# A two-layer graph kernel: layer 1's table rows made inside layer 0's loop, blocks ranked by edge count, fewer chunks fetched row by row

## The chip, the cores and the metric

One core of one Trainium2 chip. The metric is the time of one execution on the device in microseconds (us); less is better. TensorE (PE) multiplies, its weight loads are listed as PEld; VectorE (DVE), ScalarE (ACT) and GpSimd (POOL) do the other arithmetic; SyncE (SP) only issues transfers. ACT and POOL issue transfers too.

## What is computed

There are N = 3750 nodes with D = 256 features, E = 120,000 edges sorted by their destination, 8 types of edge, and 4 heads in layer 0. Each layer starts with a layernorm and a relu of x and adds its result to x.

```python
h = relu(layernorm(x))
feat_all = einsum('ni,rhid->rnhd', h, conv_weights)
e  = leaky_relu(el[src] + er[dst])
alpha = exp(e - segment_max(e, dst)) / segment_sum(...)
x = x + segment_sum(alpha * feat_all[type, src], dst) + h_bias0

h = relu(layernorm(x))
h_all = einsum('ni,rio->nro', h, W)
agg = segment_sum(h_all[src, type], dst)
x = x + layernorm(gelu(agg + h @ loop_w + h_bias1 + h)) * gamma + beta
```

The destinations are drawn unevenly: of the 30 blocks of 128 nodes the first is the target of some 22,000 edges, most of the others of two to five thousand.

## The kernel before

**Tables in memory.** For each layer the product of all nodes with the weights of all 8 types is stored as a table, one row for each node and type: `tab0` with 260 numbers a row (256 features and 4 attention terms), `tab1` with 256. The loop over edges then fetches, for each edge, the row of its source and type. Edges go in chunks of 128. A chunk is fetched in one of two ways: by one indirect transfer of POOL (line 880, called a gather below), or by 128 transfers of one row each, issued by SP or ACT after a load of 16 keys at a time into registers (lines 526 and 531; line 507 in layer 0).

**Stage A (to 257 us)** makes `tab0`, and on DVE counts the edges of each block and works out which edges each chunk holds (`edge_counts`, `units_first`).

**Stage B, layer 0's loop (257 to 1958 us)** has 32 groups of 32 chunks (4 in the first). Two chunks of one block make a pair. Within a group PE makes the attention scores (line 1986), selects those of each edge's type (line 2002), turns them over (the transpose of line 2037) and multiplies one-hot matrices with the fetched rows (`late`, line 1934, four instructions a pair); DVE makes the one-hot matrices (line 1377), the types (line 1368), the segment softmax (`attend`, from line 1403), scales the rows (line 1387) and adds the pairs into ACC (line 1359); ACT makes comparisons (lines 1752 and 1754) and stages terms (line 1766), then the exponentials (lines 1786 and 1788). The buffers hold two groups of rows. POOL waits, before each eighth chunk, for PE's pair that frees its place. PE's order at the turn of a group is written out by hand. These lines end the iteration of g; the next one begins with the transpose of line 2037 and then takes up `late` of group g from its fifth pair:

```python
                late(g, 3, 4)
                if g + 1 < NG:
                    select(g + 1)
```

In seven of the groups chunk 31 is fetched row by row by SP (`row_loads0`, line 507).

**Stage C (1958 to 2134 us)** makes `tab1`, block by block: DVE finishes layer 0's sums (`finish`, lines 1542 to 1555, and the scale of the norm, lines 939 to 943), ACT takes the root (line 1666) and the relu (line 1675), PE flips the block (lines 1868 and 1869), DVE and ACT split it into an upper part and a remainder, and PE makes three products of parts in fp32r (line 1877, 24 instructions of 512 columns a block). ACT and DVE move the results (lines 1695 and 1001), SP stores 1 MB a block. X stays on the chip.

**Stage D, layer 1's loop (2134 to 4080 us)** has 967 chunks: POOL gathers 929 of them, SP fetches 21 row by row and ACT 17, into three buffers each. PE sums each pair with one-hot matrices (line 1934), DVE adds (line 1359). The product with `loop_w` is made here as well, a block in a group, again in split parts (lines 2085, 2086, 1877, and DVE's lines 1594 to 1603).

**Stage E (to the end)** does the gelu, the layernorm and the last sums, and stores the output with 8 transfers of SP (lines 776 to 784).

Of the kernel before, what the change touches and what calls it, by code (L numbers as in the profile page):

```python
# [7 lines left out]
NB = 30  # L8
# [3 lines left out]
G = 32  # L12
# [8 lines left out]
BY_SP = [43 * j + 57 for j in range(21)]  # L21
BY_ACT = [51 * j + 80 for j in range(17)]
# [5 lines left out]
CW = 424  # L28
# [10 lines left out]
TURN = 22  # L39
# [6 lines left out]
def program(nc, x, src, dst, et, w0, al, ar, hb0, basis, comp, loopw, hb1, gam, bet, out):  # L46
    tab0 = nc.dram_tensor("tab0", [NB * 128 * NREL, ROW0], F32).ap()
    tab1 = nc.dram_tensor("tab1", [NB * 128 * NREL, D], F32).ap()
    bytes0, bytes1 = (t.rearrange("(o r) f -> o (r f)", o=1).bitcast(U8) for t in (tab0, tab1))
    w1d = [nc.dram_tensor(f"w1d{i}", [128, 2, 2304], F32).ap() for i in range(2)]  # L50
# [11 lines left out]
    with ctx:  # L62
# [12 lines left out]
        acc_at = nc.sbuf_base  # L75
        ACC = sb("ACC", [128, NB * ROW0])
        zx_at = nc.sbuf_base
        ZX = sb("ZX", [128, (2 * G + 2) * ROW0 + 4])[:, 4:(2 * G + 2) * ROW0 + 4]
        z_at = zx_at + 4 * ROW0 + 16
        Z = ZX[:, ROW0:(2 * G + 1) * ROW0]  # L80
        FE = Z.rearrange("p (s k f) -> p s k f", s=2, f=ROW0)
        STF = Z[:, 0:2 * NREL * ROW0].rearrange("p (s n) -> p s n", s=2)
        ST = [Z[:, a:a + 2 * NREL * ROW0].rearrange("p (s r f) -> p s r f", s=2, f=ROW0) for a in (0, G * ROW0)]
# [14 lines left out]
        H1 = OHZ[:, 6144:6912].rearrange("p (s f) -> p s f", s=3)  # L98
# [17 lines left out]
        ROWKEY0 = over("rowkey0", [128, KT * 128], I32, rows_at)  # L116
        wel = over("wel", [128, 2, 64], F32, z_at + 2 * G * ROW0 * 4)
        weh = over("weh", [128, 2, 64], FR, z_at + 2 * G * ROW0 * 4 + 512)
        wex = sb("wex", [128, 2, 64], FR)

        WH = (over("wh0", [128, 2, WIDE], FR, acc_at), over("wh1", [128, 2, 2048], FR, z_at + 4 * 4160))
        WX = (over("wx0", [128, 2, WIDE], FR, z_at + 4 * z0 + 32768), over("wx1", [128, 2, 2048], FR, z_at))
        WL = (over("wlh", [128, 2, 256], FR, td_at), over("wlx", [128, 2, 256], FR, td_at + 2048))
        HX = (over("hx0", [128, 2, 2, 256], FR, acc_at + 8 * WIDE), over("hx1", [128, 2, 2, 256], FR, z_at + 4 * 12480))
# [12 lines left out]
        HM = (H0, OHZ[:, 5632:6144].rearrange("p (s f) -> p s f", s=2))  # L137
# [11 lines left out]
        bse = sb("bse", [128, NB])  # L149
        t830 = sb("t830", [128, KT, NB])  # L150
        bk = sb("bk", [128, KT])
# [3 lines left out]
        bkc = sb("bkc", [128, KT])  # L155
        bkt = sb("bkt", [KT, 128])
# [3 lines left out]
        erm_at = nc.sbuf_base  # L160
        ERM = sb("ERM", [128, 1024])
        HXL = over("hxl", [128, 2, 256], FR, erm_at + 2048)
        TLB = ERM[:, 0:512].bitcast(BF16).rearrange("p (t e) -> p t e", e=128)
        TYB = ERM[:, 512:1024].bitcast(BF16).rearrange("p (t e) -> p t e", e=128)
        LW = [ERM[:, 512 * i:512 * i + 512].rearrange("p (c o) -> p c o", c=2) for i in range(2)]
# [5 lines left out]
        end61, base61, blk61 = (E61[:, KT * ENT + ENT * i:KT * ENT + ENT * i + ENT] for i in range(3))  # L171
# [160 lines left out]
        s_tu, s_sc, s_ty, s_es, s_oh, s_pick, s_eg = (sem(f"s_{n}") for n in ("tu", "sc", "ty", "es", "oh", "pick", "eg"))  # L332
        s_e2, s_et, s_pk, s_row, s_rv, s_cf, s_cc = (sem(f"s_{n}") for n in ("e2", "et", "pk", "row", "rv", "cf", "cc"))
# [13 lines left out]
        d_lw, d_lws, s_lw, s_ws = (sem(f"{n}") for n in ("d_lw", "d_lws", "s_lw", "s_ws"))  # L347
# [10 lines left out]
        d_wj = [sem(f"d_wj{j}") for j in range(4)]  # L358
        d_out = sem("d_out")
        d_q = [sem(f"d_q{i}") for i in range(6)]  # L360
        d_r = [sem(f"d_r{i}") for i in range(4)]
# [18 lines left out]
        def hx_of(layer, b, i):  # L380

            return HXA[:, i, b, :] if layer == 0 and b < ND else HX[layer][:, i, b % 2, :]

        def product_no(layer, b, j):

            if layer == 0 and b < ND:
                return 4 * b + j + 1 if j < 4 else 4 * ND + b + 1
            return 5 * b + j + 1 if layer == 0 else 5 * NB + 4 * b + j + 1

        def last_product(layer, b):  # L390

            return product_no(layer, b, 4 if layer == 0 else 3)

        def h_of(layer, b):

            return H[:, b % 2, :] if layer == 0 else H1[:, b % 3, :]

        def reuses_hx(layer, b):

            return b > 1 and (layer == 1 or b >= ND + 2)  # L400
# [46 lines left out]
        def fetched(g):  # L447

            return GROUPS[g][1] - (direct0(g) is not None)

        def landed(layer, g, k):

            if layer == 0:
                return d_fe[g % 2][0], sum(16 * fetched(i) for i in range(g % 2, g + 1, 2))
            before = sum(16 * fetched(i) for i in range(g % 2, NG, 2)) if k == 0 else 0
            return d_fe[g % 2][k], before + sum(16 * (part(i, c) == k) for i in range(g % 2, g + 1, 2) for c in range(GROUPS1[i][1])
                                               if not direct(GROUPS1[i][0] + c))
# [15 lines left out]
        def direct0(g):  # L473

            return 31 if g > 3 and g % 4 == 2 else None

        def base0(g):

            return (-1 if g else 0, 32, 0, 32)[g % 4]

        def rows0(g):

            a, n = ROW0 * (base0(g) + 1), GROUPS[g][1]
            return ZX[:, a:a + n * ROW0].rearrange("p (k f) -> p k f", f=ROW0)

        def direct_sem(g):

            return d_r[g % 4]

        def direct_uses(g):  # L490

            return sum(direct0(i) is not None for i in range(g % 4, g + 1, 4))

        def row_loads0(e, engine, g, first, last):


            k = direct0(g)
            c = GROUPS[g][0] + k
            if g >= 4 and first == 0:
                e.wait_ge(s_pair, pair_no(g - 4, k // 2) + 1)  # L500
            for p in range(first, last, 16):
                at = nc.values_load_multi_w_load_instructions(
                    ROWKEY0[c % 128:c % 128 + 1, c // 128 * 128 + p:c // 128 * 128 + p + 16], engines=[engine],
                    min_val=0, max_val=4 * ROW0 * (NB * 128 * NREL - 1), skip_runtime_bounds_check_because=
                    "a key is 8 times a node plus a type, or one of the padding's below 30000, times the bytes of a row")[1]
                for r, v in enumerate(at):
                    e.dma_start(rows0(g)[p + r:p + r + 1, k, :].bitcast(U8), bytes0[:, bass.ds(v, 4 * ROW0)]).then_inc(direct_sem(g), 16)
# [10 lines left out]
        def row_loads(e, engine, by, i, first, last):  # L518
# [6 lines left out]
            for p in range(first, last, 16):  # L525
# [4 lines left out]
                for r, v in enumerate(at):  # L530
                    e.dma_start(QROWS[slot][p + r:p + r + 1, :].bitcast(U8), bytes1[:, bass.ds(v, 4 * D)]).then_inc(d_q[slot], 16)  # L531

# [49 lines left out]
        def stores(layer, b):  # L582

            return 16 * (NB // 2 * layer + b // 2 + 2 * layer * (b % 2))
# [8 lines left out]
        def _(sp):  # L593
# [13 lines left out]
            def load_behind(b):  # L607
# [7 lines left out]
                if b == 0:  # L615
                    sp.dma_start(LW[0], loopw.rearrange("(c p) o -> p c o", p=128)).then_inc(d_lw, 16)
# [5 lines left out]
                if b == 9:  # L622
                    sp.dma_start(X[0:TAIL, NB - 1, :], x[full:N, :]).then_inc(d_x[5], 16)
                    sp.wait_ge(s_lw, 1)
                    for i in range(2):
                        sp.dma_start(w1d[i][:, :, 2048:2304], LW[1 - i]).then_inc(d_lws, 16)
                if b in (24, 26):
                    c = (b - 24) // 2
                    sp.wait_ge(s_ws, c + 1)
                    for i, t in enumerate(((W0[:, 1, :], PRD), (BAS[:, :, :, :].rearrange("p c b o -> p (c b o)"), W0[:, 0, :]))[c]):  # L630
                        sp.dma_start(w1d[i][:, c, 0:2048], t).then_inc(d_w1, 16)

            for layer in range(2):
                to = (tab0, tab1)[layer].rearrange("(b p r) f -> b p r f", p=128, r=NREL)
                for b in range(NB):
                    i = NB * layer + b
                    if layer == 1 and b == ND:
                        sp.wait_ge(s_loc, 5)
                        for k in range(2):
                            sp.dma_start(WL[k].bitcast(F32), w1d[k][:, :, 2048:2304]).then_inc(d_wj[2 + k], 16)  # L640
                    if layer == 0 and b == ND - 1:
                        sp.wait_ge(s_fr, 8)
                        for c in range(2):
                            sp.dma_start(BAS[:, c, :, :], basis.rearrange("b (c p) o -> c p b o", p=128)[c]).then_inc(d_b, 16)
                    if layer == 0 and b == ND:
                        sp.wait_ge(s_tl, ND)
                        for k in range(ND):
                            sp.dma_start(to[k][:, :, D:ROW0], ELB[:, k, :].rearrange("p (r h) -> p r h", h=4)).then_inc(d_el, 16)

                    if b == NB - 1:  # L650
# [7 lines left out]
                        if layer == 0:  # L658
                            sp.wait_ge(s_tl, i + 1)
# [1485 lines left out]
```

## Time and profile before

| | us |
|---|---|
| median of 3 runs | 4132.62 |
| lowest and highest of these | 4114.75, 4134.07 |
| the profiled execution, its own time | 4122.99 |
| its span in the trace | 4121.3 |
| busy: PE, DVE, ACT, POOL | 1955.6, 1601.0, 592.0, 1999.7 |
| chain that ended last: SP's queue at line 531 | 25% of the span |
| the same: "issue" | 25% |

All times below are in the span of the profiled execution, from its start. "Issue" is time in which an engine waited for nothing that the profile shows. A number behind "x" is a count of instructions. SPq and ACTq are the instruction queues with which SP and ACT issue transfers.

### The profile page before, as it was taken

To read this page: it belongs to the slowest core of one execution; us is meant where nothing else is said; L and a number is where in the kernel's file an instruction comes from. 1 tells how busy PE (TensorE), PEld (TensorE's weight loads), DVE (VectorE), ACT (ScalarE), POOL (GpSimd) and SP (SyncE) were. 2 spreads that over 40 slices of the span, in tenths; PEclk is the share of its full clock that TensorE was granted. 3 is DMA by queue.
4 is the path that set the end of the run, shared out by engine and by line. 5 is a ranking of instruction groups with operands and counts; after the bars stand their busy time and mean duration, and the time that the engine had idled before them with its cause. 6 is when DMAs were issued, how large, how long until landed. Compare 5 with 4: busy or idle time off the path is not lost.

```text
span 4121.3 us, 38487 instructions
## 1 busy us (share of the span) xinstructions
PE 1955.6 (47%) x8319; PEld 1490.0 (36%) x8319; DVE 1601.0 (39%) x3360; ACT 592.0 (14%) x1181; POOL 1999.7 (49%) x2113
## 2 busy tenths in 40 slices
PE   8845555555555555556972323322223232223334
PEld 7834333333343433334861322222223232223223
DVE  6745554455555555555761212122112212111224
ACT  4432222212222112220530000000000000000003
POOL 6655555555555555554026534444434444444441
PEclk9966666666666666667985656666666666566667
DMA  8453333333333333332553222222212222222221
GB/s 238 168 192 111 95 111 105 104 110 110 106 107 104 106 100 94 109 110 88 172 169 92 76 57 67 70 68 68 66 52 62 68 70 67 62 62 60 66 71 48
DMA packets 181004, 397.58 MB, mean 96 GB/s; under 512 B 52106, under 2 KB 104386, under 8 KB 172448
## 3 DMA queue, kind: packets, MB, share of 16 engines
q0 software_dynamic: 93152, 255.66, 22.5%
q1 hardware_dynamic: 83264, 137.20, 9.8%
q10 hardware_dynamic: 4352, 2.24, 0.2%
q14 instruction: 169, 1.38, 0.1%
q8 instruction: 67, 1.10, 0.1%
HBM read 320.39 MB, written 74.55 MB: 96 GB/s over the span
## 4 chain that ended last, share of the span: by engine, by line
SPq 29%; issue 25%; PE 21%; DVE 11%; another core or an unknown queue 10%; ACT 1%; DVEq 1%; DMA 0%; ACTq 0%; POOL 0%; POOLq 0%
SPq L531 25%; PE PB L1934 11%; PE PB L1877 7%; SPq L526 4%; DVE ZX L1387 4%; DVE ACC L1359 2%; DVE OHZ L1377 2%; PE PB L2002 1%; DVE ERM L1368 1%; PE PB L1986 1%; DVEq L1335 1%; PE PB L2037 0%; DMA tab<-ZX 0%; ACT OHZ L1729 0%
## 5 line engine op out<-in xcount | busy, mean ns | idle before, releaser
L880 POOL DMA_INDIRECT ZX<-tab,KI x1918 | 1825.1, 952 | 1940.9 <-PE PB L1934 1008.2
L1934 PE MATMUL PB<-ZX,OHZ 128*128 128x260 f32 (+1 forms) x3850 | 1229.2, 469 | 963.7 <-issue 549.9
L1934 PEld LDWEIGHTS PB<-ZX,OHZ 128*128 128x128 f32 x3850 | 884.0, 238 | 1220.9 <-issue 665.7
L1359 DVE TENSOR_TENSOR ACC<-ACC,PB 128x260 f32 (+1 forms) x997 | 421.9, 423 | 2282.0 <-remote 1054.9
L1877 PE MATMUL PB<-wh,hx 128*128 128x512 f32 (+2 forms) x980 | 306.0, 384 | 14.9 <-issue 8.9
L1813 ACT ACTIVATE hxl<-ERM 128x256 fp32r<-128x256 f32 x30 | 12.5, 416 | 1908.7 <-DVE ERM L1594 973.7
L1387 DVE TENSOR_TENSOR ZX<-ZX,PB 128x2048 f32<-128x2048 f32 (+1 forms) x125 | 284.1, 2273 | 0.0
L1986 PE MATMUL PB<-OHZ,ERG 128*32 128x256 bf16 x1494 | 120.3, 338 | 190.4 <-issue 179.5
L1877 PEld LDWEIGHTS PB<-wh,hx 128*128 128x128 f32 x980 | 188.7, 193 | 37.3 <-issue 10.7
L1934 PE MATMUL PB<-qs,OHZ 128*128 128x256 f32 x42 | 23.8, 670 | 347.0 <-DMA qs<-tab 270.7
L2002 PE MATMUL PB<-pick,ERM 128*128 128x16 f32 (+1 forms) x504 | 113.3, 375 | 154.8 <-DVE ERM L1368 129.5
L1877 PE MATMUL PB<-wx,hx 128*128 128x512 f32 (+2 forms) x490 | 185.1, 378 | 0.0
L2002 PEld LDWEIGHTS PB<-pick,ERM 128*128 128x128 f32 (+1 forms) x504 | 109.9, 330 | 175.8 <-DVE ERM L1368 147.1
L1766 ACT ACTIVATE ERG<-ER 128x96 bf16 x498 | 89.6, 268 | 558.4 <-PE PB L1986 407.7
L1986 PEld LDWEIGHTS PB<-OHZ,ERG 128*32 128x32 bf16 x1494 | 60.7, 112 | 256.9 <-issue 243.4
L1752 ACT ACTIVATE OHZ<-OHZ,kid 128x4096 bf16<-128x4096 bf16 (+1 forms) x32 | 115.7, 3614 | 204.4 <-DMA OHZ<-dlt 104.0
L1934 PEld LDWEIGHTS PB<-qs,OHZ 128*128 128x128 f32 x42 | 12.4, 324 | 354.5 <-DMA qs<-tab 275.4
L1377 DVE TENSOR_TENSOR OHZ<-DL,PB 128x1024 f32<-128x1024 bf16 (+1 forms) x122 | 140.2, 1212 | 0.1
L1576 DVE TENSOR_TENSOR OHZ<-DL,PB 128x4096 f32<-128x4096 bf16 (+1 forms) x31 | 133.4, 4307 | 0.0
L2085 PE MATMUL PB<-IDX,ERM 128*128 128x128 f32 x30 | 12.4, 412 | 245.7 <-DVE ACC L1603 179.1
L1754 ACT ACTIVATE OHZ<-OHZ,ones 128x4096 bf16<-128x4096 bf16 (+1 forms) x32 | 115.7, 3614 | 1.1
L2085 PEld LDWEIGHTS PB<-IDX,ERM 128*128 128x128 f32 x30 | 5.2, 172 | 259.1 <-issue 259.1
(336 smaller groups left out, 1696.8 us busy)
## 6 DMA issues: line engine op xcount, KB each, us to landing
qs<-tab SPq DMA_DIRECT2D x2688, 1.0 KB
tab<-ZX SPq DMA_DIRECT2D x34, 1024.0 KB
qa<-tab ACTq DMA_DIRECT2D x2176, 1.0 KB
OHZ<-dlt SPq DMA_DIRECT2D x31, 1024.0 KB
ZX<-tab,KI POOLq DMA_INDIRECT x1918
tab<-ZX SPq DMA_DIRECT2D x24, 1040.0 KB
ZX<-tab SPq DMA_DIRECT2D x896, 1.0 KB
TD<-typ SPq DMA_DIRECT2D x31, 256.0 KB
```

The source lines that it names most:

```text
L526: at = nc.values_load_multi_w_load_instructions(ROWKEY[c % 128:c % 128 + 1, c // 128 * 128 + p:c // 128 * 128 + p + 16], engines=[engine], ...
L531: e.dma_start(QROWS[slot][p + r:p + r + 1, :].bitcast(U8), bytes1[:, bass.ds(v, 4 * D)]).then_inc(d_q[slot], 16)
L880: pool.indirect_dma_start(to, None, tab, at).then_inc(d_fe[g % 2][part(g, k) * layer], 16)
L1359: dv.tensor_tensor(a, a, bank(done + i)[:, 0:width], ALU.add).wait_op(*previous, "sem-ge").then_inc(*o.of(s_add))
L1377: dv.tensor_tensor(OH[:, 0, c:c + w, :], DL[:, k0 + c:k0 + c + w].unsqueeze(2).to_broadcast([128, w, 128]), (iob[:, :] if c and g == NG - ...
L1387: dv.tensor_tensor(f, f, weights.unsqueeze(3).to_broadcast([128, w, 4, HD]), ALU.mult).then_inc(*o.of(s_sr))
L1576: dv.tensor_tensor(OH[:, g % 2, 0:n, :], DL[:, k0:k0 + n].unsqueeze(2).to_broadcast([128, n, 128]), lanes.unsqueeze(1).to_broadcast([128, ...
L1752: ac.activation(d, d, ACT.Abs, bias=kid[:, 0:1], scale=-1.0).then_inc(*o.of())
L1877: last = pe.matmul(to, hx[:, 128 * c:128 * c + 128], parts[u](c), start=(i == 0 and c == 0 and u == 0), stop=(i == 1 and c == 1))
L1934: last = pe.matmul(p, OH[:, slot, k + i, :], rows_, start=(i == 0), stop=(i == n - 1))
L1986: last = pe.matmul(PB[2 + half][32 * a:32 * a + 32, 256 * (m % 2):256 * (m % 2) + 256], ERG[:, q, 32 * i:32 * i + 32], DLB[:, g % 2, 2 * q ...
L2002: last = pe.matmul(to, ERM[0:32 * parts, 128 * j:128 * j + 128], pick[0:32 * parts, 0:4 * parts].rearrange("p (a h) -> p a h", h=4), start ...
```

## The change

**Ranks.** Each block gets a rank by its number of edges, least first (`ranks`, new; block 29, the short one, stays last). Edges are taken in order of rank, so the large block comes near the end and block of rank r is always complete by the end of group r + 4. This adds some 20 small operations to DVE's count in stage A.

**Table rows of layer 1.** From group 4 on, each group of layer 0's loop also makes one block of `tab1`: DVE finishes block r after its one-hot matrices, ACT does the root, the relu and six copies, PE makes 4 quarters of 512 columns, the product with `loop_w` and the residual, in plain fp32 and with nothing split, and then the flip of the next block, all behind `select(g + 1)`. SP loads and stores x of a block and stores a quarter at a time, reading the block's number from a table into a register. Weights and buffers lie where X lay; X is written to memory (`xn`) and read back with 6 transfers before layer 1. After the loop the last three blocks are left.

**Rows.** Layer 0 fetches no chunk row by row; layer 1 fetches 11 by SP and 9 by ACT. The split products and the work for `loop_w` in layer 1's loop go. The output is stored with 30 transfers, each after a load of the block's number.

```diff
-BY_SP = [43 * j + 57 for j in range(21)]
-BY_ACT = [51 * j + 80 for j in range(17)]
+BY_SP = [88 * j + 84 for j in range(11)]
+BY_ACT = [90 * j + 150 for j in range(9)]
...
+        def finished_in(g):
+
+            return g - 4
...
-                    for ahead, first, last in ((3, 0, 48), (2, 48, 96), (1, 96, 128)):
-                        if g + ahead < NG and direct0(g + ahead) is not None:
-                            row_loads0(sp, SYE, g + ahead, first, last)
...
+                r = finished_in(g)
+                if 0 <= r and g < NG - 1:
+                    store_block(r)
+                    if r:
+                        store_table(r - 1)
+                    load_block(r + 2)
...
+            for b in range(0, NB, 5):
+                sp.dma_start(X[:, b:b + 5, :], xn[b:b + 5].rearrange("b p f -> p b f")).then_inc(d_back, 16)
...
+            for b in range(NB):
+                t = block_rows(sp, SYE, b, out)
...
+                sp.dma_start(t, X[0:t.shape[0], b, :]).then_inc(d_out, 16)
...
+                if finished_in(g) >= 0:
+                    finish(finished_in(g))
...
+                r = finished_in(g - 1)
+                if r > 0:
+                    move_quarter(r - 1, 0)
+                    move_quarter(r - 1, 1)
+                if r >= 0:
+                    normed(r)
+                if r > 0:
+                    move_quarter(r - 1, 2)
+                    move_quarter(r - 1, 3)
+                    move_own(r - 1)
+                if r >= 0:
+                    move_flipped(r)
                 ac.wait_ge(s_z, g + 1)
                 ac.activation(fe, fz, ACT.Exp).then_inc(*o.of(s_fx))
...
+            def block_products(r):
+
+
+                pe.wait_ge(s_ht, r + 1)
...
+                for j in range(4):
+                    if j > 1:
+                        pe.wait_ge(s_ev, moved(r, j - 2))
+                    for c in range(2):
+                        last = pe.matmul(quarter_bank(j)[:, :], HT[:, c, :], W1[:, c, 512 * j:512 * j + 512], start=(c == 0), stop=(c == 1))
+                    last.then_inc(s_mm, 1)
+                pe.wait_ge(s_ev, moved(r, 2))
+                pe.matmul(PB[2][:, 0:D], ones[0:1, :], HB1[:, :], start=True, stop=False)
+                for c in range(2):
+                    pe.matmul(PB[2][:, 0:D], HT[:, c, :], LWS[:, c, :], start=False, stop=False)
+                for c in range(2):
+                    last = pe.matmul(PB[2][:, 128 * c:128 * c + 128], HT[:, c, :], ident[:, :], start=False, stop=(c == 1))
+                last.then_inc(s_mm, 1)
...
                 if g + 1 < NG:
                     select(g + 1)
+                r = finished_in(g)
+                if r > 0:
+                    block_products(r - 1)
+                if r >= 0 and g + 1 < NG:
+                    flip_block(r)
             late(NG - 1, 4, 16)
...
-            for b in range(NB):
-                columns(1, b, 0)
-                columns(1, b, 1)
-                if b + 1 < NB:
-                    flip(1, b + 1)
-                columns(1, b, 2)
-                columns(1, b, 3)
...
+            for r in range(finished_in(NG - 1), NB):
+                flip_block(r)
+                block_products(r)
...
-                    if u - units_of(g)[0] == 3 and g < NB:
-                        own_flip(g)
-                    if u - units_of(g)[0] == 11 and g < NB:
-                        own_product(g)
```

## Rows read from the trace of the kernel before

**Rows 1.** Stages B to E: us, busy of PE PEld DVE ACT POOL, clock, DMA, GB/s.
```profile
257.00:1958.00 1701.00, 936.47 (x4312) 658.05 (x4313) 879.76 (x1771) 337.97 (x630) 939.95 (x991) 0.66 0.37 105
1958.00:2134.00 176.00, 172.28 (x778) 141.22 (x777) 135.11 (x410) 90.84 (x180) 1.04 (x1) 0.98 0.53 183
2134.00:4080.00 1946.00, 627.68 (x2174) 492.95 (x2174) 385.49 (x648) 28.23 (x61) 888.08 (x929) 0.63 0.23 66
4080.00:4121.30 41.30, 14.35 (x48) 11.20 (x48) 27.85 (x97) 29.55 (x94) 12.45 (x18) 0.73 0.28 94
```

**Rows 2.** The chain of waits in stage D, shares by line.
```profile
by line: SPq L531 52.7%; issue 36.7%; SPq L526 9.1%; PE PB L1934 1.0%; DVE ACC L1359 0.2%; PE PB L1877 0.1%; DMA qs<-tab 0.1%; DVE ACC L1603 0.0%; DVEq L1346 0.0%; DVE X L1620 0.0%; PE PB L2085 0.0%; PE PB L2086 0.0%; DVEq L1359 0.0%; DVEq 
```

**Rows 3.** The waits in stage D: us in total, times, longest.
```profile
POOL ZX L880 <- PE PB L1934: 623.1, 31, 35.5
```

**Rows 4.** Busy time by stretch, columns as in rows 1: three stretches within stage D.
```profile
2134.00:2235.20 101.20, 24.92 (x65) 17.09 (x65) 11.12 (x14) 0.91 (x2) 75.54 (x79) 0.55 0.36 104
2653.90:2720.50 66.60, 23.49 (x87) 18.32 (x85) 15.19 (x27) 0.91 (x2) 42.53 (x45) 0.71 0.32 92
2720.50:2750.40 29.90, 7.99 (x29) 6.81 (x30) 2.01 (x5) 0.91 (x2) 1.44 (x2) 0.56 0.03 7
```

**Rows 5.** SP's single rows (buffer qs) in these three stretches, in their order.
```profile
L531 SPq DMA_DIRECT2D qs<-tab x59: 2/688/1398, 2134.6 to 2232.4; - x59
...
L531 SPq DMA_DIRECT2D qs<-tab x61: 3/228/736, 2655.2 to 2720.2; - x61
...
L531 SPq DMA_DIRECT2D qs<-tab x70: 227/228/263, 2720.5 to 2750.2; - x70
```

**Rows 6.** The instructions of line 880 in stage D: ns min/median/max, and idle time before.
```profile
L880 POOL DMA_INDIRECT ZX<-tab,KI x929: 951/957/1025, 2134.1 to 4029.3; - x186
...
  issue: 261.5, 858
```

**Rows 7.** POOL's gathers, single ones from the timeline, with the idle time before.
```profile
2134.12 1.02 POOL L880 DMA_INDIRECT ZX<-tab,KI  x1 [170.68 <-DMA tab<-ZX]
...
2245.41 0.95 POOL L880 DMA_INDIRECT ZX<-tab,KI  x1 [11.99 <-remote]
```

**Rows 8.** The chain of waits in stage C: one block's products of 29.
```profile
1962.89 5.45 PE PB L1877 x24
```

**Rows 9.** ACT's groups of instructions: a copy of 512 columns, a load of a table.
```profile
L1695 ACT ACTIVATE ZX<-PB 128x512 f32<-128x512 f32 x105 | 62.3, 597 | 63.3 <-PE PB L1877 61.0 <-DMA tab<-ZX 2.4
...
L1666 ACT ACT_TABLE_LOAD x2 | 2.6, 1283 | 0.9 <-PEq L2132 0.9
```

**Rows 10.** PE's timeline at the turn of one group of stage B.
```profile
1002.33 4.65 PE L1934 MATMUL PB<-ZX,OHZ 128*128 128x260 f32 x20
...
1028.12 0.59 PE L1934 MATMUL PB<-ZX,OHZ 128*128 128x260 f32 x1 [1.52 <-issue]
...
1034.46 2.10 PE L1934 MATMUL PB<-ZX,OHZ 128*128 128x260 f32 x4
1040.86 3.60 PE L2002 MATMUL PB<-pick,ERM 128*128 128x16 f32 x16 [4.30 <-DVE ERM L1368]
1045.99 0.47 PE L2037 MATMUL PB<-IDX,E 128*128 128x128 f32 x1 [1.53 <-issue]
```

**Rows 11.** POOL's first gather after that turn.
```profile
1052.57 0.95 POOL L880 DMA_INDIRECT ZX<-tab,KI  x1 [4.80 <-PE PB L1934]
```

**Rows 12.** DVE's groups in stage C: the largest of finish's operations.
```profile
L1546 DVE TENSOR_TENSOR H<-ACC,rc 128x256 f32<-128x256 f32 x29 | 12.3, 425 | 1.0
```

**Rows 13.** PE's timeline in stage D while POOL runs: one pair of three alike.
```profile
2189.58 2.07 PE L1934 MATMUL PB<-ZX,OHZ 128*128 128x256 f32 x4 [9.13 <-issue]
```

**Rows 14.** Loads of row keys into registers on SP, whole span.
```profile
L526 SPq TENSOR_LOAD <-rowkey x168: 3/1242/1450, 2133.3 to 4042.9; - x168
```

**Rows 15.** PE's first residual sum that frees an output block, stage E.
```profile
4096.37 1.06 PE L2120 MATMUL PB<-ACC,FW 128*128 128x256 f32 x2
```

**Rows 16.** DVE's groups in stage A: one step of the split of layer 1's weights.
```profile
L1010 DVE TENSOR_TENSOR ZX<-ZX 128x1024 f32<-128x1024 f32 x4 | 4.9, 1225 | 0.1
```

More of the change, by code:

```diff
@@ L38 @@
 SIGNS = 21
-TURN = 22
+TURN = 23
 ALU = mybir.AluOpType
@@ L471, in place_of @@
             return 3 * (by is BY_ACT) + i % 3, i // 3
[L473 to L479, printed above, removed]
         def rows0(g):
[L483 to L507, printed above, removed]
+            return FE[:, g % 2, 0:GROUPS[g][1], :]
         def unit_of(k):
@@ L1690, in columns, with upper @@
+            def upper(b):
+                ac.wait_ge(s_hm, b + 1)
+                if reuses_hx(b):
+                    ac.wait_ge(s_mm, product_no(b - 2, 4))
+                ac.activation(hx_of(b, 0), H0[:, b % 2, :], ACT.Copy).then_inc(*o.of(s_hi))
+            def columns(b, j):
+                s = b % 2
+                ac.wait_ge(s_mm, product_no(b, j))
                 if b > 1:
-                    ac.wait_ge(d_tab[s], stores(layer, b))
-                if layer == 0 and b >= ND:
+                    ac.wait_ge(d_tab[s], stores(b))
+                if b >= ND:
@@ new lines, in turned, with stage @@
+            def turned(g):
+                d = DLB[:, g % 2, 0:GROUPS[g][1], :].rearrange("p k e -> p (k e)")
+                ac.wait_ge(d_dlb[g % 2], 16 * (g // 2 + 1))
+                ac.activation(d, d, ACT.Abs, bias=kid[:, 0:1], scale=-1.0).then_inc(*o.of())
+                ac.wait_ge(*o.last())
+                ac.activation(d, d, ACT.Relu, bias=ones[:, 0:1], scale=-1.0).then_inc(*o.of())
+            def stage(g):
+                k0, n = GROUPS[g]
+                at = nc.values_load_multi_w_load_instructions(
+                    b32[k0 // 128:k0 // 128 + 1, k0 % 128 // 2:(k0 % 128 + n) // 2], engines=[SE],
+                    min_val=0, max_val=(NB - 1) * 32, skip_runtime_bounds_check_because=
+                    "the number of the block is clamped to NB - 1 on the chip")[1]
+                if g:
+                    ac.wait_ge(s_sc, all_scored(g - 1))
+                for q in range(n // 2):
+                    ac.activation(ERG[:, q, :].rearrange("p (i r) -> p i r", i=3), ER3[:, :, bass.ds(at[q], 32)],
+                                  ACT.Copy).then_inc(*o.of(s_eg if q == n // 2 - 1 else None))
@@ L1809, in _ @@
[L1809 to L1817 removed]
+            for j in range(4):
+                ac.wait_ge(d_st[j], 16 * NB)
```

974 lines of the change are left out of this document (475 added, 499 removed).

## The prediction, made before the result was known

> **What bounds the kernel now.** I cut the span at its stages [rows 1]. No engine is full in stage B (PE is busy for 936 of 1701 us, POOL for 940) or in stage D (628 and 888 of 1946); stage C is PE alone, 172 of 176 us at a granted clock of 0.98, which is the upper level, 2.4 GHz.
>
> In stage D the chain of waits [rows 2] names SP's queue: lines 531 and 526 hold 62% of it, the single rows and the loads of their keys. POOL, which gathers nine chunks of ten, stands still for 623 us in 31 waits for PE [rows 3]; PE in turn has no rows from SP. Look at SP's pace [rows 4, 5]: while POOL runs it issues 59 rows in 101.2 us or 61 in 66.6 (1.09 us each), and while POOL stands 70 in 29.9 (0.43 each). So SP's 21 x 128 = 2688 rows set the end, and POOL's runs slow SP down. A gather alone is 0.957 busy and 261.5/858 = 0.30 of issue, 1.26 us [rows 6].
>
> In stage B I looked for the ring that repeats every 53 us (1701/32). POOL waits for PE's late pairs of the group before, to have a place; PE makes the next of these only after the transpose of line 2037, which comes after select [rows 10]: select at 1040.86, the transpose at 1045.99, POOL's restart at 1052.57 after 4.80 us of waiting [rows 11]. What is put between select and that transpose lengthens the ring.
>
> **Stage C goes.** It lasts 176 us, with 30 x 24 instructions of PE, 5.45 us a block [rows 8], until POOL's first gather at 2134.12 [rows 7]. Three blocks remain behind the loop, and nothing hides them: flip, copy, products, copies, in turn. I work out below 9.7 us of PE a block; with a copy and a semaphore on both sides I take 11, and about 5 for the last store (my estimate: a copy and a transfer; bounds 2 and 15). That is 38 us instead of 176: **-138** (bounds -110 and -150).
>
> **Layer 0 gets longer.** Products of a block: 4 quarters x 2 halves of D, in plain fp32, which the trace lists as two instructions each, so 16 of 512 columns. One of 260 columns takes 4.65/20 = 0.23 us at the upper clock and 2.10/4 = 0.53 at 1.2 GHz [rows 10]; by columns 512 take 0.46 or 1.05, so 7.3 or 16.8 us. The own row (h_bias, loop_w, residual) is 6 of 256 and 4 of 128 columns, 1.9 us at the upper clock, and the flip 0.5, like line 2037's. That is 9.7 us at 2.4 GHz, some 21 at 1.2. ACT's copies take 0.60 each [rows 9]; those of quarters 0 and 1 hide behind the next quarter's 1.8 us, the last before the flip does not: +1.0 with its two semaphores. Now beside it: the 1.53 us between select and the transpose, in which DVE's sum is made, are covered by the products: -1.5. And PE's clock has to rise once in a turn, at present during the first pairs behind the transpose, then during the products; I count that cost as moved. 9.7 + 1.0 - 1.5 = 9.2 us. It happens in 27 groups (g = 5 to 31): **+248**. The bounds are 0 (the ring has slack that I don't see) and 21 x 27 = 567.
>
> What else is in the turn and costs nothing while those 9.2 us cover it: DVE's finish, five operations of 0.425 [rows 12] and some seven below 0.2, 3.3 us ahead of attend (if the cover were gone, 3.3 x 27 = 89); ACT's root, relu and six copies, about 5 us, and two loads of tables of 1.28 us [rows 9], which switch from Exp to Sqrt and back and lie in ACT's idle time (it is busy for 338 of 1701 us); the second half of the quarters stands behind ACT's wait for finish, which ends about 5 us after select, before PE has quarter 2. On SP a group gets one load and two stores of x and the table, with reads of the block's number of 1.24 us [rows 14]; behind its waits stand the masks of the group after next, needed a period later. The traffic grows by about 1.4 MB in 62 us, 22 GB/s over 105, where stage C carries 183 [rows 1].
>
> The trace shows 1283 ns for a table load and no further stop. The Trainium skill (ScalarE: Activation LUTs, What ACT_TABLE_LOAD costs and Table sets) says to batch functions by set and puts a switch at about 2.66 us, of which about 1380 ns are a drain. It speaks against this change; with one switch of a group on the path the sum by it would be some 27 x 2.7 = 72 us higher, by the rows none.
>
> The seven chunks that SP fetched go to POOL, 7 x 1.26 = **+9**. SP's rows there lie beside the ring: I find no longer turn in those seven groups.
>
> **Layer 1's loop gets shorter.** Gathers 929 to 947, rows on SP 2688 to 11 x 128 = 1408, on ACT to 1152, which is less. I take the pace of the rows. The first stretch holds 79 gathers and a pause of 12 us [rows 4, 7], 111 us in all, with 59 rows and 28 more in the pause. The other 868 gathers at 66.6/45 = 1.48 us [rows 4] are 1285 us, in which SP issues 1285/1.09 = 1179 rows; 142 are left over, at 0.43 us 61. Together 1457. The same sum for the kernel before: 850 x 1.48 = 1258 us with 1154 rows, 1447 left over, 622 us, with the 111 in all 1991, against 1946 measured. So I scale: 1457 x 1946/1991 = 1424, **-522**. The bounds: POOL's gathers without a pause, 947 x 1.26 = 1193, and the pace of the rows at its worst, 1408 x 1.09 = 1535 plus the slow start, some 1600. I take the middle one because it gives the kernel before within 2.3%. The work of loop_w that goes was beside this chain.
>
> **The ends.** Output in 30 stores, each behind a load of 1.24 us [rows 14] and some 0.4 us of issue: 30 x 1.65 = 49 us in a row on SP from the first free block at about 4097.4 [rows 15], to 4147 and a landing, against 4121: **+27** (bounds 0, if the loads run ahead, and +35). The ranks in stage A: seven operations of 29 x 29 = 841 numbers, about 1 us each [rows 16], and some 15 small ones, less the split of layer 1's weights, four of 1.225 us and four cheaper: **+3** (bounds 0 and +12).
>
> **The sum.** 4123 - 138 + 248 + 9 - 522 + 27 + 3 = 3750. It stands on the profiled execution, whose 4122.99 us (span 4121.3) lie 0.23% below the median of 4132.62. About 0.5% is what a measurement of this kernel can tell from no change.
>
> **Rivals.** First, the products are hidden: the ring has slack where POOL waits, and the 248 us don't come. For it speaks that POOL is busy for 55% of stage B; against it that its wait ends with pairs behind the transpose [rows 10, 11]. About **3500**.
>
> Second, layer 1's loop keeps the pace of its first stretch throughout, since POOL now runs nearly without pause: 79 gathers and 87 rows in 111 us. 947/79 x 111 = 1331 us, with 1043 rows, 365 left over at 0.43: 1488 us, 64 more than I take, **3815**. For it: the slow steps come after POOL has run for a while; against it: the later stretches.
>
> Third, all products run at the lower clock: 21 instead of 9.7 us, **4050**. For it speaks 1034.46, ten us ahead of the turn, at the lower level; against it 1002.33, nine us behind the transpose of the group before, at the upper [rows 10], since PE works without a break from select on.
>
> Fourth, slower: the products fall into PE's slow steps. While POOL has long been running, PE issues one instruction in about 2 us (1028.12 [rows 10]), and a pair of four takes 11.2 us in stage D (9.13 of waiting and 2.07 [rows 13]), 2.8 us each instead of 0.3. Products, own row and flip are 30 such instructions; half of them in slow steps would be 15 x 2.5 x 27 = 1010 us more, **4760**. It decides from six of the 30 on (6 x 2.5 x 27 = 405 us, more than the 373 gained). Against it: POOL stops behind its second, short run because the pairs behind the transpose are not made, and PE's instructions from 1034.46 to the transpose run at their pace [rows 10, 11].
>
> **How the numbers follow.** The forecast has 0.66, the first rival 0.09, the second 0.14, the third 0.04, the fourth 0.07. The range of 3540 to 3980 leaves out the first, third and fourth, 0.20 in all; it takes in half to one and a half of the ring's 248 us together with 80 us to either side in layer 1's loop. Faster by over 0.5% are all but the fourth, less a little for cases that add up: 0.91; within 0.5% 0.02; slower 0.07.
>
> **What would show it.** The changed profile should have PE's products between select and the transpose of about 10 us, a period near 62 us from group 5 on and 53 before, layer 0's loop near 1960 us; some 38 us between its last pair and the first gather; layer 1's loop near 1424 us, with POOL's waits for PE far below 623 us, and SP's rows at about 1 us; a last stretch of about 68 us with SP's loads in its chain. I am wrong if the period stays near 53, if it passes 75, or if layer 1's loop stays over 1600 us.

## The result and the profile after

The changed kernel takes 3768.66 us (median of 10 runs, 3752.82 to 3779.44), the kernel before 4125.33 (median of 10). The ratio is 0.9133, 95% interval 0.9113 to 0.9152: faster by 8.7%. The profiled execution of the changed kernel took 3765.68 us, its span 3764.0.

The forecast was 3750 us, close by in the sum. The terms were not as close, so I cut both spans at the same events and set them side by side. "Turn" is PE's transpose that begins a group (line 2037 before, 2074 after); the two rows below, one of each kernel, give its first and last start.

```profile
L2037 PE MATMUL PB<-IDX,E x32: 372/473/476, 255.4 to 1905.8; 128*128 128x128 f32 x31, 128*16 128x128 f32 x1
```

```profile
L2074 PE MATMUL PB<-IDX,E x32: 270/272/477, 268.6 to 2133.4; 128*128 128x128 f32 x31, 128*16 128x128 f32 x1
```

POOL's first gather of layer 1 starts at 2221.7 (before: 2134.1, [rows 7]); PE's last instruction of that loop starts at 3715.0 (before: 4079.2).

| from ... to | before | after | difference | predicted |
|---|---|---|---|---|
| start ... first turn | 255.4 | 268.6 | +13.2 | +3 |
| first ... last turn (layer 0's loop) | 1650.4 | 1864.8 | +214.4 | +257 |
| last turn ... first gather of layer 1 | 228.3 | 88.3 | -140.0 | -138 |
| first gather ... last pair of layer 1 | 1945.1 | 1493.3 | -451.8 | -522 |
| last pair ... end | 42.1 | 49.0 | +6.9 | +27 |
| span | 4121.3 | 3764.0 | -357.3 | -373 |

Four of five terms are off, by +10, -43, +70 and -20 us, and nearly cancel. That the sum came so close is luck. All but the fourth row together cost 94 us.

The same stages in the profile after, with the columns of [rows 1] (stage A first; layer 0's loop; the three blocks behind it; layer 1's loop; the end):

```profile
0.00:246.50 246.50, 203.60 (x987) 185.23 (x987) 159.19 (x423) 102.10 (x212) 137.89 (x158) 0.93 0.57 194
246.50:2188.00 1941.50, 1207.37 (x5074) 772.93 (x5074) 967.41 (x2066) 508.20 (x900) 966.47 (x1014) 0.70 0.38 112
2188.00:2221.70 33.70, 30.47 (x101) 15.73 (x99) 8.62 (x25) 12.60 (x26) 1.04 (x1) 1.00 0.28 102
2221.70:3715.70 1494.00, 604.49 (x1934) 446.47 (x1934) 348.87 (x559) 1.49 (x2) 907.84 (x947) 0.65 0.31 88
3715.70:3764.00 48.30, 14.06 (x48) 10.97 (x48) 27.69 (x95) 29.42 (x94) 12.45 (x18) 0.68 0.24 80
```

PE is far from full in layer 1's loop: it is busy for 604 of 1494 us, 40%, where it was 628 of 1946, 32%. The chain of waits of that loop names the same line as in [rows 2] (495 is line 531 of the kernel before, 490 its line 526):

```profile
by line: SPq L495 49.6%; issue 44.3%; SPq L490 5.4%; SPq L780 0.4%; PE PB L1932 0.2%; DMA qs<-tab 0.1%
```

**The turn of a group after.** PE's timeline, which answers to [rows 10]: select ends, the products follow at once, and the transpose of line 2074 comes 14.7 us after select began, where it came 5.1 us after it.

```profile
1251.68 3.60 PE L2007 MATMUL PB<-pick,ERM 128*128 128x16 f32 x16 [4.30 <-DVE ERM L1381]
1255.12 8.68 PE L2043 MATMUL PB<-w,ht 128*128 128x512 f32 x16
1264.08 0.69 PE L2046 MATMUL PB<-hb1s,ones 1*128 1x256 f32 x2 [0.28 <-ACT st L1744]
...
1266.34 0.27 PE L2074 MATMUL PB<-IDX,E 128*128 128x128 f32 x1
...
1268.10 2.79 PE L1932 MATMUL PB<-Z,OHZ 128*128 128x260 f32 x12
```

The granted clock in the first and the later part of the products (columns of [rows 1]) rises from the lower level to the upper. The first four of the sixteen start 0.99, 0.85, 0.86 and 0.67 us ahead of the next one, all later ones 0.43:

```profile
1255.10:1258.50 3.40, 3.40 (x6) 1.52 (x7) 3.11 (x7) 0.00 (x0) 1.90 (x2) 0.53 0.41 105
1258.50:1264.10 5.60, 5.32 (x14) 2.10 (x12) 1.45 (x9) 3.84 (x7) 0.00 (x0) 1.00 0.34 125
```

POOL restarts 4.8 us behind the transpose instead of 6.6 [rows 10, 11], since the pairs there now begin at the upper clock (2.79 us for twelve instructions, 0.23 each; the granted clock from 1266.4 to 1271.0 is 1.00, and from 1046.0 to 1052.5 in the kernel before it was 0.65):

```profile
1271.16 0.95 POOL L881 DMA_INDIRECT Z<-tab,KI  x1 [13.78 <-PE PB L1932]
```

**SP's rows after.** The busy table of two stretches of layer 1's loop, one with POOL running and one with it standing (columns of [rows 1]):

```profile
2763.00:2795.00 32.00, 15.10 (x48) 11.12 (x48) 9.45 (x14) 0.00 (x0) 23.02 (x24) 0.66 0.34 96
2830.20:2846.30 16.10, 3.89 (x11) 3.21 (x12) 0.68 (x2) 0.00 (x0) 0.12 (x1) 0.53 0.05 13
```

SP's single rows in the first 101 us of the loop and in these two stretches:

```profile
L495 SPq DMA_DIRECT2D qs<-tab x37: 4/700/1451, 2229.2 to 2319.4; - x37
...
L495 SPq DMA_DIRECT2D qs<-tab x23: 3/224/761, 2762.9 to 2793.7; - x23
...
L495 SPq DMA_DIRECT2D qs<-tab x38: 3/225/720, 2830.5 to 2846.1; - x38
```

With POOL standing a row takes 16.1/38 = 0.42 us, as before [rows 5]. With POOL gathering almost without a break it takes 32.0/23 = 1.39 in this stretch, and in the first stretch 37 rows go where 59 went.

**Stage A and the end.** The groups of PE's instructions in stage A, the products of the kernel before and after:

```profile
L1877 PE MATMUL PB<-wh,hx 128*128 128x424 f32 (+1 forms) x500 | 149.6, 370 | 13.7 <-issue 8.9 <-DVE hx L981 4.6 <-ACT hx L1684 0.2
```

```profile
L1884 PE MATMUL PB<-wh,hx 128*128 128x424 f32 (+1 forms) x500 | 152.9, 377 | 22.1 <-DVE hx L980 14.6 <-DVE ACC L1279 4.3 <-issue 2.8
```

PE's idle time behind DVE's split grows from 4.6 to 14.6 us. I read it thus: DVE now counts ranks between the blocks, and its part of the next block's table comes late. On SP the load of one block's number for the output costs 0.27 us, not the 1.24 that 16 keys cost [rows 14]:

```profile
L518 SPq TENSOR_LOAD <-nbi x28: 267/274/518, 3738.1 to 3760.7; - x28
```

### The profile page after: what moved, and what is told of

Read it like the earlier page. It is cut to its first block, busy times and chain, and to the rows that moved or that the text cites. A ratio compares the mean times of both kernels' runs of the same rounds, so it can differ in the third digit from the quotient of the medians.

```text
span 3764.0 us, 31789 instructions
## 1 busy us (share of the span) xinstructions
PE 2060.0 (55%) x8140; PEld 1431.3 (38%) x8140; DVE 1511.8 (40%) x3166; ACT 653.8 (17%) x1234; POOL 2025.7 (54%) x2137
## 4 chain that ended last, share of the span: by engine, by line
issue 23%; SPq 22%; PE 22%; another core or an unknown queue 15%; DVE 13%; ACT 2%; DVEq 1%; POOL 0%; DMA 0%; POOLq 0%; ACTq 0%
SPq L495 20%; PE PB L1932 8%; DVE Z L1400 5%; PE PB L2043 5%; PE PB L1884 3%; PE PB L2007 3%; DVE ACC L1372 3%; SPq L490 2%; DVE ERM L1381 1%; ACT L1652 1%; PE PB L2048 1%; DVEq L1348 1%; PE PB L2046 1%; DVE OHZ L1390 0%
## 5 line engine op out<-in xcount | busy, mean ns | idle before, releaser
L881 POOL DMA_INDIRECT Z<-tab,KI x1943 | 1854.2, 954 | 1547.1 <-PE PB L1932 752.4
L1932 PE MATMUL PB<-Z,OHZ 128*128 128x260 f32 (+1 forms) x3886 | 1218.4, 460 | 970.6 <-issue 816.7
L1932 PEld LDWEIGHTS PB<-Z,OHZ 128*128 128x128 f32 x3886 | 853.1, 228 | 1262.9 <-issue 1003.9
L1400 DVE TENSOR_TENSOR Z<-Z,PB 128x2048 f32<-128x2048 f32 (+1 forms) x125 | 284.1, 2273 | 0.0
L2043 PE MATMUL PB<-w,ht 128*128 128x512 f32 x480 | 262.5, 709 | 1.8 <-ACT ht L1762 1.8
L1827 ACT ACT_TABLE_LOAD x1 | 1.3, 1283 | 1135.4 <-PE PB L1932 1135.4
L1884 PE MATMUL PB<-wh,hx 128*128 128x424 f32 (+1 forms) x500 | 152.9, 377 | 22.1 <-DVE hx L980 14.6
L1932 PE MATMUL PB<-qs,OHZ 128*128 128x256 f32 x22 | 13.4, 713 | 276.0 <-DMA qs<-tab 276.0
L2043 PEld LDWEIGHTS PB<-w,ht 128*128 128x128 f32 x480 | 109.2, 234 | 132.9 <-issue 130.3
L1744 ACT ACTIVATE st<-PB 128x512 f32<-128x512 f32 x120 | 68.3, 590 | 373.6 <-PE PB L2043 194.9
L1884 PEld LDWEIGHTS PB<-wh,hx 128*128 128x128 f32 x500 | 99.6, 199 | 27.3 <-ACT hx L1666 16.8
```

The costliest lines, as they stand in the source:

```text
L881: pool.indirect_dma_start(to, None, tab, at).then_inc(d_fe[g % 2][part(g, k) * layer], 16)
L1400: dv.tensor_tensor(f, f, weights.unsqueeze(3).to_broadcast([128, w, 4, HD]), ALU.mult).then_inc(*o.of(s_sr))
L1884: last = pe.matmul(to, hx[:, 128 * c:128 * c + 128], parts[u](c), start=(i == 0 and c == 0 and u == 0), stop=(i == 1 and c == 1))
L1932: last = pe.matmul(p, OH[:, slot, k + i, :], rows_, start=(i == 0), stop=(i == n - 1))
L2043: last = pe.matmul(quarter_bank(j)[:, :], HT[:, c, :], W1[:, c, 512 * j:512 * j + 512], start=(c == 0), stop=(c == 1))
```

## The experiments

What stood open: whether SP's rows alone carry the gain; what would end layer 1's loop if they were fewer; whether the products of a block really lie on the ring of layer 0's loop; whether the loads of tables do; and whether the products can be put where they are hidden.

The experiments ran on three chips, on which the kernel before took 4136.41 us (experiments 1 to 4), 4090.35 (5 to 8) and 4129.51 (9 and 10). So times are compared as ratios to the kernel before on the same chip; 0.01 of ratio is 41 us. A stage that two kernels share tells more than the ratio where the rest differs: layer 0's loop of the kernel before, from first to last turn, took 1650.4 us in the trace above and 1649.8, 1644.6 and 1655.9 in experiments 1, 8 and 10, on the three chips.

**1. The lists of rows alone, in the kernel before.**

```diff
-BY_SP = [43 * j + 57 for j in range(21)]
-BY_ACT = [51 * j + 80 for j in range(17)]
+BY_SP = [88 * j + 84 for j in range(11)]
+BY_ACT = [90 * j + 150 for j in range(9)]
...
-                for n in range(5 * b, min(5 * b + 5, 8 * len(BY_ACT))):
+                for n in range(3 * b, min(3 * b + 3, 8 * len(BY_ACT))):
```

> The kernel before with nothing of the change but the lists of chunks fetched row by row in layer 1 (11 on SP, 9 on ACT; ACT's loads spread over 3 steps of 16 rows a block instead of 5, as the shorter list needs it). Theory: SP's rows set the end of layer 1's loop, so this alone takes the loop from 1946 to about 1500 us and the whole to about 3670 us, faster than the full change, because all the rest of the change together costs about 90 us (its stages: +13, +214, -140 and +7 us). Rival: the loop of the full change owes its gain to the loop_w products that left it, and this stays above 3900 us.

Measured 3643.45 us, ratio 0.882 (0.8794 to 0.8845), against the full change's 0.9133: 129 us apart by the ratios. The stretch of its layer 1 loop:

```profile
2134.50:3598.30 1463.80, 644.20 (x2174) 498.69 (x2174) 385.73 (x649) 28.24 (x61) 905.21 (x947) 0.67 0.30 87
```

The loop falls from 1945 to 1464 us with all of the products of loop_w still in it. So the two lists are the whole gain of the change and more, and the rest of it costs some 125 us (3764.0 against 3639.4 of span): by the table above 94 us outside layer 1's loop, and 30 in it. The 30 are not much more than one program's own spread: the same layer 1 loop took 1481.8, 1469.9 and 1485.3 us in experiments 5 to 7.

**2 to 4. Fewer rows in the changed kernel:** 7 chunks on SP and 8 on ACT; 11 on SP and none on ACT; none at all.

```diff
-BY_SP = [88 * j + 84 for j in range(11)]
-BY_ACT = [90 * j + 150 for j in range(9)]
+BY_SP = [128 * j + 100 for j in range(7)]
+BY_ACT = [112 * j + 70 for j in range(8)]
```

> The changed kernel with 7 chunks on SP and 8 on ACT instead of 11 and 9. Theory that SP's rows still set the end (1408 rows at 1.05 us overall): with 896 rows SP needs some 940 to 1170 us and POOL takes over, 952 gathers at 1.26 us and its pauses for PE's slow steps: a loop of 1300 to 1350 us instead of 1494, in all 3570 to 3620 us. Rival, that POOL's runs and PE's slow steps set the end already: five gathers more, 3765 to 3775 us.

> The changed kernel with SP's 11 chunks kept and none on ACT. If SP's pace is bound by POOL's gathers alone, the loop stays within 30 us of 1494 and the whole near 3765 us. If ACT's rows take turns from SP's, SP's rows go faster by a tenth or more and the whole falls to 3650 us or less.

> The changed kernel with every chunk of layer 1 gathered by POOL, 967 of them. Theory that SP's rows set the end: they are gone, POOL takes 967 x 1.26 = 1218 us and its pauses for PE, some 100 to 150 us: a loop of 1320 to 1370 us, in all 3590 to 3640 us. Rival, that POOL with PE sets the end already: 20 gathers more, 3790 us or above.

Measured 3675.07, 3720.94 and 3665.95 us (ratios 0.8884, 0.8999, 0.8866). Layer 1's loop in the three, in this order:

```profile
2223.50:3626.00 1402.50, 644.82 (x1934) 463.78 (x1934) 347.93 (x557) 1.49 (x2) 912.83 (x952) 0.65 0.32 94
```

```profile
2221.30:3678.00 1456.70, 611.46 (x1934) 450.80 (x1934) 348.69 (x559) 0.56 (x2) 916.49 (x956) 0.65 0.31 90
```

```profile
2216.30:3609.50 1393.20, 646.22 (x1934) 454.74 (x1934) 347.83 (x557) 0.70 (x2) 927.07 (x967) 0.64 0.32 94
```

Without any rows the loop is 100 us shorter, though POOL has 20 gathers more: SP's rows still ended the loop of the changed kernel. But it does not fall to the 1320 to 1370 us I expected, nor does the loop with 7 and 8 chunks fall to 1300 to 1350 (it takes 1402), though SP is done there at 3451 us, 151 us ahead of POOL's last gather. What is next is seen in POOL's idle time; here are the lines of its gathers in the changed kernel and in the one without rows.

```profile
L881 POOL DMA_INDIRECT Z<-tab,KI x947: 954/960/1025, 2221.7 to 3683.4; - x190
...
  issue: 273.4, 887
  PE PB L1932: 148.9, 18
  remote: 132.5, 41
```

```profile
L881 POOL DMA_INDIRECT Z<-tab,KI x967: 954/960/1025, 2216.3 to 3585.4; - x194
...
  issue: 279.0, 916
  remote: 136.6, 37
...
  PE PB L1932: 27.4, 13
```

POOL's waits for PE's pairs, which stood without SP's rows, fall from 148.9 to 27.4 us. Waits that the trace puts down to no engine ("remote") remain in both, 132.5 us in 41 and 136.6 in 37. ACT's rows do slow SP's: without them the loop is 37 us shorter in spite of nine gathers more, and while POOL gathers a row of SP takes 1.16 us instead of 1.30. The whole, 3721 us, lies between the two outcomes that I had named.

**5. The products twice.**

```diff
-                    for c in range(2):
+                    for c in (0, 1, 0, 1):
                         last = pe.matmul(quarter_bank(j)[:, :], HT[:, c, :], W1[:, c, 512 * j:512 * j + 512], start=(c == 0), stop=(c == 1))
```

> The changed kernel with the four quarters of each block's products computed twice over (the second result replaces the first). Theory that the products lie on the ring of layer 0's loop, between select and the transpose: 16 instructions more of 0.44 us, 7.0 us a group in 27 groups and 7 in each of the three blocks behind the loop, a period of 69 us instead of 62 and 3950 to 3985 us in all. Rival, that the ring has slack and something else made the period longer: below 3800 us.

Measured 3935.92 us, ratio 0.961 (0.9565 to 0.9655): 0.0477 above the changed kernel's, or 197 us of 4125 (the spans differ by 172.5). PE's products and its turns:

```profile
1319.73 15.86 PE L2043 MATMUL PB<-w,ht 128*128 128x512 f32 x32
```

```profile
L2074 PE MATMUL PB<-IDX,E x32: 270/272/476, 266.2 to 2293.9; 128*128 128x128 f32 x31, 128*16 128x128 f32 x1
```

Sixteen instructions more take 7.2 us, and layer 0's loop becomes 2027.7 us from first to last turn, 162.9 more or 6.0 in each of 27 groups. The time lies 14 us below what I expected, on the chip where the kernel before is 1% faster too; by the ratios it is 197 us of the 30 x 7.2 = 216 that were added. The products lie on the ring.

**6. No square root, so no switch of tables.** A copy stands in for the root; that part of the norm is left out.

```diff
-                root(r, r + 1, FIN + r)
+                ac.wait_ge(s_ve, FIN + r)
+                ac.activation(sd[:, r:r + 1], ve[:, r:r + 1], ACT.Copy).then_inc(*o.of(s_sd))
```

> The changed kernel without the square root of layer 1's norm (a copy stands in its place, so this part of the norm is left out), and with it both loads of tables in each group. Theory, from the chain of waits, which holds 1.28 us of the load for the root in a group: period down by 1.0 to 1.5 us, 27 to 40 us in all, near 3730 us. By the 2.66 us of the Trainium skill's page (ScalarE: Activation LUTs, What ACT_TABLE_LOAD costs) a switch it would be 72 us, near 3695. Rival, as the prediction had it, that the loads hide: within 5 us of 3766.

Measured 3728.82 us, which seems to be what the first theory gave. But the ratio is 0.9104 (0.9062 to 0.9146), no more than 0.0029 or 12 us below the changed kernel's, and not told from it. Of the 36 us between the two spans, 23 lie in layer 1's loop, which the edit doesn't touch. The turns:

```profile
L2075 PE MATMUL PB<-IDX,E x32: 272/272/475, 268.7 to 2120.4; 128*128 128x128 f32 x31, 128*16 128x128 f32 x1
```

Layer 0's loop is 1851.7 us, 13.1 less and not 27 to 40. It is 5 us less than the shortest of the same program (1861.6, 1860.9 and 1857.0 in experiments 2 to 4), so the gain is 5 to 13 us, 0.2 to 0.5 a group. The two loads that this run saves are these, of ACT's groups in the changed kernel from 560 to 2134 us:

```profile
L1652 ACT ACT_TABLE_LOAD x26 | 33.4, 1283 | 0.5
L1793 ACT ACT_TABLE_LOAD x25 | 32.1, 1283 | 0.4
```

**7 and 9. The products later.** In the seventh they go behind the last pairs of the group before, with ACT's copies behind its exponentials. In the ninth SP's stores of the table also go one group later, and layer 1 has no rows.

```diff
                 late(g - 1, cuts(g)[2], 16)
+                r = finished_in(g - 1)
+                if r > 0:
+                    block_products(r - 1)
+                if r >= 0:
+                    flip_block(r)
                 if g + 1 < NG:
                     scores(g + 1, 0)
...
-                    if r:
-                        store_table(r - 1)
+                    if r > 1:
+                        store_table(r - 2)
```

> The changed kernel with a block's products and flip put behind the last of the pairs of the group before, ahead of the scores, and ACT's copies behind its exponentials. The transpose then follows select as in the kernel before. If only the place between select and the transpose costs, the period falls to 54 to 56 us and the whole to 3560 to 3620. If PE's slow steps, which begin some 9 us after POOL's restart, catch the products, their 30 instructions and 30 weight loads take about 0.7 us each: a period of 70 us or more and 3950 us or above.

> The kernel with the products later, and SP's stores of the table one group later as well, so that they no longer stand in SP's queue ahead of the loads of the targets; and no chunks by rows in layer 1. Theory, from the trace of the products-later kernel (ACT waits 8 us for targets that SP could not issue before the last quarter was stored): the period falls from 61.4 to 55 to 58 us, layer 0 by 100 to 170, layer 1's loop by 70 to 100 as without rows before: 3480 to 3560 us. Rival, that PE's slow steps on the products hold the period: 61 us again, near 3650.

Measured 3738.41 and 3741.46 us, ratios 0.9128 (0.9085 to 0.9171) and 0.9061 (0.9033 to 0.9090): the seventh is not told from the changed kernel and is neither of the outcomes that I had named, and the ninth is 0.02 above the fourth, its like in layer 1, and above both of its outcomes. Layer 0's loop, from first to last turn, takes 1847.5 us in the seventh and 1934.1 in the ninth, against 1864.8. In the seventh the transpose does not follow select as it did in the kernel before:

```profile
1305.96 3.60 PE L2006 MATMUL PB<-pick,ERM 128*128 128x16 f32 x16 [4.92 <-DVE ERM L1381]
1314.46 0.48 PE L2073 MATMUL PB<-IDX,E 128*128 128x128 f32 x1 [4.91 <-DVE E L1417]
```

It comes 8.5 us after select began, against 5.1 [rows 10], as DVE's finish (1310.46 to 1313.79) stands ahead of the sum that the transpose needs and no products cover it now. The prediction had priced this at 3.3 us a group, 89 in all, if the cover were gone; the expectations of the seventh and of the ninth, which has the same 8.5 us, leave it out. Also, SP stands in its own queue before the stores of the quarters, and the targets of the next group come late for ACT:

```profile
1363.19 3.71 ACT L1722 ACTIVATE OHZ<-OHZ,kid 128x4096 bf16<-128x4096 bf16 x1 [8.06 <-DMA OHZ<-dlt]
```

The ninth takes this last wait away, and it gets worse. Its PE timeline shows the quarters torn apart:

```profile
1317.56 3.44 PE L2043 MATMUL PB<-w,ht 128*128 128x512 f32 x4 [7.77 <-issue]
...
1371.04 3.60 PE L2043 MATMUL PB<-w,ht 128*128 128x512 f32 x8
1384.59 3.78 PE L2043 MATMUL PB<-w,ht 128*128 128x512 f32 x4 [9.96 <-issue]
```

POOL has restarted at 1363.12 there. The first eight instructions, 8 to 12 us later, keep their pace; then the products stop for 10 us. In all, PE's products of line 2043 waited 324.9 us for "issue" in layer 0's loop of the ninth; in the changed kernel, whose products lie where POOL stands, they had no such wait. In the seventh there are 103.4 us of it already. That is the fourth rival's mechanism, in the place where it acts. How the 7.6 us by which the seventh's groups are longer than those of the kernel before (61.4 against 53.8) divide among these causes was not tried.

**8 and 10. The kernel before with no rows in layer 1, and with 4 and 4** (the edit of the eighth is shown; the tenth has lists of four chunks each and a third line that spreads ACT's loads).

```diff
-BY_SP = [43 * j + 57 for j in range(21)]
-BY_ACT = [51 * j + 80 for j in range(17)]
+BY_SP = []
+BY_ACT = []
```

> The kernel before with every chunk of layer 1 gathered by POOL and nothing else changed (layer 0 keeps its seven chunks by rows). From the changed kernel with no rows, whose loop took 1393 us: 4121 - 1945 + 1393 = 3570 us, 100 us below the same choice in the changed kernel, as the table rows made inside layer 0's loop cost more than they save. If the products of loop_w, which stay in the loop here, hold PE back, 3620 us or above.

> The kernel before with 4 chunks by rows on SP and 4 on ACT in layer 1. If rows cost nothing as long as SP is done early, the loop loses eight gathers, 10 us, against no rows at all (3564 us): 3550 to 3560. If rows slow PE or POOL, 3570 us or more.

Measured 3563.80 us, ratio 0.8705 (0.8673 to 0.8736), and 3582.58, ratio 0.8675 (0.8651 to 0.8699). The intervals overlap: whether 4 and 4 is better than none stays open. The second median is 23 us above what I expected, on a chip where the kernel before is 1% slower; its layer 1 loop, 1398.0 us against 1391.7, did not lose the 10 us of eight gathers. Both beat the changed kernel by some 5% (0.8705/0.9133 = 0.953, 0.8675/0.9133 = 0.950), with edits of two and three lines.

The 1391.7 us of the eighth, with all of the products of loop_w in the loop, equal the 1392.8 of the fourth without them: those products cost nothing that can be seen there. The spans of the two differ by 98.6 us, 97.5 of them outside layer 1's loop (+14, +212, -136, +7), close to the 100 I expected; the ratios give 66.

## Why the prediction came out as it did

**SP's rows set the end of layer 1's loop: right, and shown** by experiments 1 and 4. **The size was wrong, -522 against -452,** and it is luck that other terms made up for it. The step that failed is the pace of the rows: "1285 us, in which SP issues 1285/1.09 = 1179 rows". I took the 1.09 us of one stretch for a constant of the time in which POOL runs. Counted over the whole loop from the start times in the two traces (a run of POOL ends at a pause of over 2.5 us), SP issued 1089 rows in 1160.9 us of POOL's runs before, 1.07 us each, and 922 in 1196.6 us after, 1.30 each. The pace depends on how long POOL has been running: in the first 3 us of a run a row takes 0.48 us before and 0.57 after, from 9 us on 1.91 and 1.97. So the pace at a given point of a run is much the same in both kernels, and the mix is not: with fewer waits for rows, 62 runs of 18.7 us on average became 49 of 24.4, and the time past the ninth us grew from 52% to 63% of the runs. The pauses, with the end behind the last run, shrank from 754 to 293 us, and a row in them went from 0.47 to 0.60 us, as the first 2 us of a pause are still slow (1.28 and 1.63). No run changed the length of POOL's runs alone, so this is read from the traces and not tried. ACT's rows add to it: in the first stretch ACT issues 60 rows where it issued 12, and SP's fall from 59 to 37. Scaling by the kernel before, which I took for a safeguard, could not catch this, as it keeps the mix of that kernel. The second rival, which keeps the pace of the first stretch (1.28 us a row), gave 1488 us for the loop, and 1494 came; it deserved more than 0.14, though that stretch itself now took 37 rows.

**The products lengthen the ring: right, and shown** by experiment 5. 9.2 us a group were predicted and 8.2 came: from PE's turn at 522.15 us to the last at 2133.36 there are 26 groups, 62.0 us each; before, from 560.70 to 1905.79, 25 groups of 53.8. The 9 us for seven more gathers are inside this. The copies' wait is 0.28 us where I took a whole microsecond with its semaphores, and the flip takes 0.2 where I took 0.5. The rise of the clock was moved, as counted: the products of the group shown take 8.68 us where I had 7.3, as their first four instructions run at the lower clock, and the restart of POOL gains 1.8. The third rival (all products at the lower clock) is out: from the fifth on they start 0.43 us apart, at a granted clock of 1.00.

**The loads of tables cost next to nothing: as predicted.** In the chain of waits of the changed kernel they do appear:

```profile
1322.10 0.59 issue
1322.68 1.28 ACT L1652
1323.98 0.21 ACT sd L1652
```

Taking the switch away gave 13.1 us at most over 27 groups, 0.5 a group. PE's only wait for ACT's copies behind the load is 0.28 us a group (6.9 us in 25), and it is gone in experiment 6: without the load, PE's own products end almost as late. The Trainium skill (ScalarE: Activation LUTs, What ACT_TABLE_LOAD costs) puts a switch at 2.66 us, 1283 ns of load and the rest a drain. The load agrees with the rows, 1283 ns; no row shows the drain (ACT stood idle for 0.5 us in all ahead of 26 loads), and the estimate by the page's figure, 72 us, did not come.

**Stage C: right**, -140 against -138, with 33.7 us for the three blocks and PE busy for 30.5 of them. **Stage A: too small**, +13 against +3: I priced DVE's operations by their own time and did not ask who waits for DVE's next split. That this is the cause is read from PE's idle time and was not tried. **The end: too large**, +7 against +27: I took the row of a load of 16 keys for a load of one number.

**What stays open.** Why PE, SP and ACT slow down while POOL has been gathering for some 10 us, the trace does not tell; the kernel before and the changed one show it alike. With rows gone, layer 1's loop takes 1393 us instead of 967 x 1.26 = 1218. Of the 175 between, 137 are POOL's waits that the trace puts down to no engine, 27 its waits for PE, and most of the rest lies behind the last gather. That the slow steps cause these waits is not shown.

## What to carry to other kernels

A change that bundles parts is worth a table of stages before it is believed: here one part gained some 480 us and the others lost 95 to 125, and the sum hid it. Work moved off a stage of its own into a loop pays only if it lands where the loop's ring has slack; a turn with the bounding engine on the ring gives back, group by group (27 x 8), more than the stage cost (140). A pace read from a stretch must be split by whether the disturber runs or stands, and by how long it has been running, since the change will alter their shares.

## What the runs showed of the hardware that I had not expected

- Moving a chunk of 128 rows from POOL's one gather (1.26 us) to single rows costs SP 128 x 0.42 = 54 us where POOL stands and 128 x 1.30 = 166 where it gathers (the mean of the changed kernel's loop); of the changed kernel's variants, layer 1's loop was shortest with none of them (1393 us).
- The slowing grows with the length of POOL's run: SP's rows take about 0.5 us each in its first 3 us and 1.9 to 2.0 from 9 us on, in the kernel before and in the changed one.
- A load of one number into a register of SP takes 0.27 us, one of 16 keys 1.24.
- A link in the chain of waits is no measure of what its removal brings: 1.28 us of a load in the chain, 0.5 us of gain at most.
- Chips differ by more than some of the effects looked for: the kernel before took 4090 us on one and 4136 on another, 1.1%.
